# Two graph layers on one Trainium2 core: six of 128 adjacency loads cut into 120 and 8 rows, four gathers and one preparation put earlier

## The chip, the cores and the metric

The kernel runs on one core of a Trainium2 chip. The time is the device time of one execution in microseconds (us). The kernel before was run three times: 957.25, 955.73 and 954.14 us, median 955.73. One further execution was recorded by the hardware profiler; it took 955.24 us, of which 953.2 us lie between its first and its last instruction (the span). All views below are of that execution.

## The reference

N = 8192 nodes with D = 128 features. `adj` is an 8192 x 8192 float32 matrix, drawn with about two ones in a row, so it is 268 MB of which nearly all is zero. The layers need the neighbours of each node, and those are known only when the whole matrix has been read.

```python
def reference(x, adj, L0_W, L0_att, W_msg, b_msg, W_ih, W_hh, b_ih, b_hh):
    h = maximum(layernorm(x), 0)
    # layer 0: graph attention, 4 heads of 32
    wh = (h @ L0_W).reshape(n, 4, 32)
    e = leaky_relu((wh . a_src)[:, None, :] + (wh . a_dst)[None, :, :], 0.2)
    att = softmax(where(adj[..., None] > 0, e, -9e15), axis=1)
    x = x + einsum('njh,jhf->nhf', att, wh).reshape(n, -1)
    # layer 1: sum over neighbours, message, GRU cell
    h = maximum(layernorm(x), 0)
    msg = relu((adj @ h) @ W_msg.T + b_msg)
    r, z, n = gates of (msg @ W_ih.T + b_ih, h @ W_hh.T + b_hh)
    return x + (1 - z) * n + z * h
```

## The kernel before

The kernel works on tiles of 128 rows, 64 of them, in NG = 16 groups of G = 4 tiles. It has two phases.

**The stream (up to about 742 us).** SyncE (SP) loads `adj` in 128 pieces. Piece n is half of a tile's rows: 128 rows of 4096 float32, one row of 16 KB on each partition, 2 MB in all (line 507). There are four slots in `adj_in`, and piece n goes into slot n mod 4. SP issues piece n only when ScalarE (ACT) has finished with piece n-4 (line 515, semaphore `ind_done`). ACT turns each piece into an indicator (line 697, `ind`), which needs that the piece has landed (line 695: the slot's semaphore, which a whole transfer raises by 16) and that TensorE (PE) has used the piece three before. PE packs eight columns into one number (lines 965 and 968), VectorE (DVE) finds the largest of these (line 1455) and makes lists of neighbours out of them. While the pieces of group s come, DVE, PE and ACT also do three older groups' work (the attention of layer 0, its softmax, the second normalization), woven in by `body(s, ...)` on each engine. GpSimd (POOL) issues the indirect gathers that the lists ask for: `rows(s)` fetches 12 x 128 rows of 528 bytes for the attention of group s (line 569), `values(s)` fetches 9 x 128 single entries of `adj` as the edges' values (line 587), `low_rows(q)` and `high_rows(q)` fetch rows of layer 1's table `g_table` for group q (lines 597 and 606; 4 and 5 gathers). ACT writes `g_table` back to HBM group by group (line 720).

**What comes behind the last piece.** The last group's rows are gathered by `rows_of_last` (line 578): slots 0 and 1 of three tiles, then of the fourth, then slot 2 of all four, each part behind a wait for DVE's `idx_done` (indices of line 1528 and, for slot 2, line 1523). POOL then issues `values(13)`, `values(14)`, `low_rows(11)` and `low_rows(12)`, waits until all 16 blocks of `g_table` are written (semaphores `g_out`), and issues `high_rows(0)` to `high_rows(15)`, with `values(15)` ahead of `high_rows(12)` and `low_rows` 13 to 15 between the last ones. PE adds up a group's edges in `aggregate2` (lines 1188 and 1190) with matrices that DVE makes in `prepare(q)` out of the edges' rows and values (lines 1780 and 1782), and the GRU cell follows on PE, ACT and DVE (lines 1199 to 1224, 855 to 869, 1794 to 1815). SP stores each group's result (line 519).

The order on every engine is the order of the code; nothing reorders it. `edges2(15)` (lines 1650 to 1669) makes the last group's edge list and raises `idx2_done`, for which `values(15)` waits.

Of the kernel before, what the change touches and what calls it, by code (L numbers as in the profile page):

```python
# [14 lines left out]
P = 128  # L15
# [3 lines left out]
T = N // P  # L19
G = 4  # L20
NG = T // G
# [2 lines left out]
EPS = 1e-5  # L24

SLOTS = 4

# [17 lines left out]
E2 = 9  # L47
# [14 lines left out]
def gat_gru_kernel(nc, x, adj, weight, att, W_msg, b_msg, W_ih, W_hh, b_ih, b_hh, out):  # L62
    ctx = ExitStack()
    with ctx:
        def sb(name, shape, dt=F32):
            return ctx.enter_context(nc.sbuf_tensor(name, shape, dt))

        def sem(name):
            return ctx.enter_context(nc.semaphore(name))
# [39 lines left out]

        adj_in = sb("adj_in", [P, SLOTS, PIECE])  # L110
        ind = sb("ind", [P, IND + 1, N // 2], BF16)
# [223 lines left out]
        w_in = sem("w_in")  # L335
        adj_sem = [sem(f"adj_in{i}") for i in range(SLOTS)]
        iota_done = sem("iota_done")
# [122 lines left out]
        def units(m):  # L460
            a = m - 1 + (m > 2) + (m > 4) + (m > 6) + (m > 8)
            return (a, a + 1) if m in (2, 4, 6, 8) else (a,) if 1 <= m <= 12 else ()

        def landed(q):
            return 16 * SLOTS_OF[0] * (q // RING2 + 1)

# [34 lines left out]
        with nc.Block() as block:  # L501

            @block.sync
            def _(sp):
                def load(tile, half, slot):
                    a, b = CUT[half], CUT[half + 1]
                    sp.dma_start(adj_in[:, slot, 0:b - a], adj[bass.ds(tile * P, P), a:b]).then_inc(adj_sem[slot], 16)  # L507

                for c in range(0, T // XC, 2):
                    sp.dma_start(x1[:, c * XC:(c + 1) * XC, :], x_rows[:, c * XC:(c + 1) * XC, :]).then_inc(x_in[c], 16)  # L510
                for n in range(SLOTS):
                    load(n // 2, n % 2, n)
                for n in range(SLOTS, 2 * T):
                    sp.wait_ge(ind_done, n - SLOTS + 1)
                    load(n // 2, n % 2, n % SLOTS)

                for q in range(NG):
                    sp.wait_ge(fin_done, q + 1)
                    sp.dma_start(out_rows[:, q * G:(q + 1) * G, :], fin[:, q % 2]).then_inc(out_done[q % 2], 16)
                sp.wait_ge(over_ready, 1)  # L520
                general = sp.value_load(over_i[0:1, 0:1], min_val=0, max_val=1)
                for par in range(2):
                    sp.wait_ge(out_done[par], 16 * (NG // 2))
                with sp.If(general < 1):
                    sp.sem_inc(passed_pool, 1)
                with sp.Else():
                    sp.wait_ge(gen_bias_done, 1)
                    for r in (0, 32, 64):
                        sp.dma_start(b_raw[r:r + 1, 0:3 * D], b_ih.rearrange("(o d) -> o d", o=1)).then_inc(gen_bias_in, 16)
                        sp.dma_start(b_raw[r:r + 1, 3 * D:6 * D], b_hh.rearrange("(o d) -> o d", o=1)).then_inc(gen_bias_in, 16)  # L530
                        sp.dma_start(b_all[r:r + 1, 4 * D:5 * D], b_msg.rearrange("(o d) -> o d", o=1)).then_inc(gen_bias_in, 16)
                    sp.wait_ge(gen_clear, 1)
                    sp.dma_start(all_rows, wh_rows[:, :, 0:D]).then_inc(gen_all, 16)
                    sp.dma_start(child, wh_rows[:, :, D:TW]).then_inc(gen_all, 16)
                    with sp.Fori(0, T) as i:
                        sp.wait_ge(gen_tile, i + 1)
                        sp.dma_start(adj_row, adj[bass.ds(i * P, P), :]).then_inc(gen_in, 16)
                        sp.dma_start(gen_x, x[bass.ds(i * P, P), :]).then_inc(gen_in, 16)
                    sp.wait_ge(gen_tile, T + 1)
                    sp.dma_start(all_rows, g_rows).then_inc(gen_all, 16)  # L540
                    with sp.Fori(0, T) as i:
                        sp.wait_ge(gen_tile, i + (T + 1))
                        sp.dma_start(adj_row, adj[bass.ds(i * P, P), :]).then_inc(gen_in, 16)
                        sp.wait_ge(gen_final, i + 1)
                        sp.dma_start(out[bass.ds(i * P, P), :], gen_out).then_inc(gen_stored, 16)
                    sp.wait_ge(gen_stored, 16 * T)

            @block.gpsimd
            def _(pool):
# [25 lines left out]
                def rows_of_last(tiles_of, slots):  # L575
                    for t in tiles_of:
                        for k in slots:
                            nc.gpsimd.indirect_dma_start(
                                out=rows_last[:, t, k, :], out_offset=None, in_=wh_table,
                                in_offset=bass.IndirectOffsetOnAxis(ap=idx[:, (NG - 1) % 2, t, k:k + 1], axis=0),  # L580
                                bounds_check=N, oob_is_err=False,
                            ).then_inc(gathered[(NG - 1) % 2], 16)

                def values(s):
                    pool.wait_ge(idx2_done, s + 1)
                    for k in range(E2):
                        nc.gpsimd.indirect_dma_start(  # L587
                            out=val2[:, s, k:k + 1], out_offset=None, in_=adj_values,
                            in_offset=bass.IndirectOffsetOnAxis(ap=val_idx2[:, s % 2, k:k + 1], axis=0),
                            bounds_check=N * N - 1, oob_is_err=False,  # L590
                        ).then_inc(values_in[s % 2], 16)
# [45 lines left out]
                rows_of_last(range(G - 1), (0, 1))  # L637
                pool.wait_ge(idx_done, NG + 1)
                rows_of_last((G - 1,), (0, 1))
                pool.wait_ge(idx_done, NG + 2)  # L640
                rows_of_last(range(G), (2,))
                values(NG - 3)
                values(NG - 2)
                for q in range(EARLY, NG - 3):
                    low_rows(q)
# [14 lines left out]
                with pool.Else():  # L660
                    for q in range(SCAN_PRE):
                        pool.wait_ge(scan_landed[q], low_landed(q + SCAN_PRE))
                    for q in range(NG - RING2, NG):
                        pool.wait_ge(edges_landed[q % RING2], landed(q))
                    for par in range(2):
                        pool.wait_ge(g_out[par], 16 * (NG // 2))
                    pool.sem_inc(gen_clear, 1)

            @block.scalar
            def _(act):  # L670
# [19 lines left out]
                def indicate(s, t, half):  # L690
                    tile = s * G + t
                    slot = (2 * t + half) % SLOTS
                    if tile * 2 + half >= IND:
                        act.wait_ge(pack_done, tile * 2 + half - IND + 1)
                    act.wait_ge(adj_sem[slot], (s * 2 + (2 * t + half) // SLOTS + 1) * 16)
                    a, b = CUT[half], CUT[half + 1]
                    nc.scalar.activation(ind[:, (tile * 2 + half) % IND, :], adj_in[:, slot, 0:b - a].bitcast(I32), ACT.Relu, bias=1.0, scale=-1.0,  # L697
                                         accum_out=empty[:, bass.ds(tile * 2 + half, 1)]).then_inc(ind_done, 1)
# [613 lines left out]
            def _(dve):  # L1312
# [8 lines left out]
                def restart():  # L1321
                    dve.sem_clear(dve_step)
                    steps[0] = 0
# [448 lines left out]
                def prepare(q):  # L1772
                    if q >= 2:
                        dve.wait_ge(agg2_mm, q - 1)
                    dve.wait_ge(values_in[q % 2], 16 * E2 * (q // 2 + 1))
                    for h in (1, 0):
                        w = own2[:, q % 2, h]
                        for t in range(G):
                            k = 5 * h + t
                            V.tensor_scalar(w[:, t, :], iota1[:, t * P:(t + 1) * P], edge_row2[:, q, k:k + 1], val2[:, q, k:k + 1],  # L1780
                                            ALU.is_equal, ALU.mult)
                    ins = V.tensor_scalar(own2[:, q % 2, 0, G:2 * G, :].rearrange("p k r -> p (k r)"), iota1[:], edge_row2[:, q, G:G + 1],
                                          val2[:, q, G:G + 1], ALU.is_equal, ALU.mult)
                    ins.then_inc(own2_done, 1)
# [42 lines left out]
                    V.tensor_reduce(over1[:], over[:, 7:14], AX.X, ALU.max).then_inc(over_done, 1)  # L1827

                prepare(0)
                edges2(NG - 1)  # L1830
                restart()
                for q in (1, 2):
                    prepare(q)
                for q in range(NG):
                    if q == NG - 2:
                        dve.wait_ge(over_mm, 1)
# [151 lines left out]
```

## Time and profile before

| | us |
|---|---|
| median of 3 runs (lowest, highest) | 955.73 (954.14, 957.25) |
| profiled execution, its time | 955.24 |
| its span | 953.2 |
| PE, DVE, ACT, POOL busy | 690.6, 748.8, 657.5, 525.6 |
| load of a piece, issue to landing, median of 128 | 18.2 |
| chain that ended last: loads of `adj` | 49% |
| chain that ended last: ACT line 697 / POOL line 606 | 14% / 8% |

The page of a profile gives busy times by engine, then 40 slices of the span, then the chain that ended last: from the last instruction back, at each step to what released it. A share in that chain is time on the path to the end; a busy time is not. "DMA share" in a view of windows is the mean busy share of the core's 16 DMA engines, and GB/s is what they moved.

### The profile page before, as it was taken

The page shows a single profiled execution, that of the slowest core. Times are in us where ns is not written, and L with a number is a line of the kernel's source. Part 1 is how long each engine was busy: PE and PEld are TensorE (multiplying, and loading weights), DVE is VectorE, ACT ScalarE, POOL GpSimd, SP SyncE. Part 2 cuts the span into 40 slices and gives each one's busy share as a digit, 9 for nine tenths or more (in the row PEclk, how much of TensorE's full clock was granted, in tenths as well). Part 3 has the DMA queues.
Part 4 walks back from the last instruction along what each step waited for, and adds up shares of the span by engine and source line. Part 5 has one row for each costly group of instructions (what it writes and reads, how often), then busy time and mean ns, then how long its engine had stood idle before and what let it go on. Part 6 is the DMA issues. An engine that isn't in the chain of part 4 may idle for free.

```text
span 953.2 us, 12291 instructions
## 1 busy us (share of the span) xinstructions
PE 690.6 (72%) x3349; PEld 427.8 (45%) x3349; DVE 748.8 (79%) x3099; ACT 657.5 (69%) x669; POOL 525.6 (55%) x518
## 2 busy tenths in 40 slices
PE   1686765677776857676777777696868677999976
PEld 0353423445444434343454444354435474566643
DVE  8667686889878889797888888777878786898763
ACT  1786765979797878888787868787877644445522
POOL 4021166173545637373736475756677577777771
PEclk9997887988978798788787788868887579999998
DMA  9999999999999999999999999999996102333231
GB/s 293 418 418 420 420 412 405 406 409 416 412 419 408 410 399 399 407 400 408 396 408 380 405 395 404 407 400 392 388 402 238 29 5 72 72 82 83 53 77 51
DMA packets 55749, 305.49 MB, mean 320 GB/s; under 512 B 13825, under 2 KB 31442, under 8 KB 39296
## 3 DMA queue, kind: packets, MB, share of 16 engines
q1 hardware_dynamic: 27936, 274.74, 70.9%
q0 software_dynamic: 17152, 23.15, 8.5%
q10 hardware_dynamic: 10592, 6.82, 2.4%
q8 instruction: 27, 0.44, 0.2%
q14 instruction: 42, 0.34, 0.1%
HBM read 295.65 MB, written 12.71 MB: 323 GB/s over the span
## 4 chain that ended last, share of the span: by engine, by line
DMA 49%; ACT 16%; PE 10%; POOL 10%; DVE 7%; issue 5%; SPq 1%; ACTq 0%; POOLq 0%; DVEq 0%
DMA adj_in<-in_adj 49%; ACT ind L697 14%; POOL adj_in L606 8%; PE ps L968 3%; POOL adj_in L597 1%; PE ps L947 1%; POOL val L587 1%; DVE cand L1455 1%; SPq L507 1%; PE ps L1041 1%; DVE rows_in L1407 1%; PE ps L989 1%; PE ps L965 1%; ACT adj_in L747 0%; PE ps L1188 0%
## 5 line engine op out<-in xcount | busy, mean ns | idle before, releaser
L697 ACT ACTIVATE ind<-adj_in 128x4096 bf16<-128x4096 int32 x128 | 462.3, 3612 | 96.6 <-DMA adj_in<-in_adj 90.4
L968 PE MATMUL ps<-ind,bit_w 128*128 128x512 bf16 x1024 | 301.3, 439 | 65.3 <-ACT ind L697 65.1
L587 POOL DMA_INDIRECT val<-in_adj,val_idx x144 | 152.1, 1056 | 205.1 <-DVE val_idx L1669 152.1
L569 POOL DMA_INDIRECT rows_in<-wh_table,idx x180 | 193.0, 1072 | 61.8 <-issue 61.8
L968 PEld LDWEIGHTS ps<-ind,bit_w 128*128 128x128 bf16 x1024 | 110.5, 111 | 224.5 <-ACT ind L697 83.6
L1455 DVE MAX8 cand<-ps 128x8 f32<-128x256 f32 x256 | 90.9, 417 | 34.2 <-PE ps L968 33.8
L606 POOL DMA_INDIRECT adj_in<-g_table,idx x80 | 81.6, 1021 | 24.4 <-issue 24.1
L965 PE MATMUL ps<-idx_r,idx_w 128*128 128x512 bf16 x128 | 60.3, 471 | 21.4 <-ACT ind L697 21.3
L1021 PE MATMUL ps<-rows_in,ident 128*128 128x132 f32 x120 | 34.7, 385 | 47.7 <-DVE rows_in L1572 47.7
L613 POOL DMA_DIRECT2D wh_table<-rows_in x16 | 12.1, 757 | 85.8 <-DVE rows_in L1407 85.8
L1021 PEld LDWEIGHTS ps<-rows_in,ident 128*128 128x128 f32 x120 | 26.7, 274 | 54.9 <-DVE rows_in L1572 54.9
L1780 DVE TENSOR_SCALAR adj_in<-iota,edge_row,val 128x128 f32<-128x128 f32 x128 | 34.7, 360 | 8.5 <-PE ps L1190 8.5
L1635 DVE TENSOR_TENSOR list_arena<-iota,off 128x1024 bf16<-128x1024 f32 x32 | 38.0, 1228 | 0.6
L1041 PE MATMUL ps<-wT,hT 128*128 128x128 f32 x120 | 23.2, 353 | 19.4 <-ACT hT L710 19.4
L855 ACT ACTIVATE ownT<-ps,bias_in 128x512 f32<-128x512 f32 x16 | 11.0, 687 | 33.5 <-PE ps L1190 33.5
L965 PEld LDWEIGHTS ps<-idx_r,idx_w 128*128 128x128 bf16 x128 | 17.6, 137 | 34.9 <-ACT ind L697 17.3
L989 PE MATMUL ps<-cm_rest,ownT 128*128 128x70 f32 x120 | 27.7, 408 | 7.6 <-DVE cm_rest L1540 7.6
L1022 PE MATMUL ps<-rows_in,ident 128*128 128x132 f32 x120 | 31.9, 360 | 0.0
L597 POOL DMA_INDIRECT edges_more<-g_table,idx x28 | 26.6, 948 | 8.5 <-issue 8.5
L1023 PE MATMUL ps<-rows_in,ownT 128*128 128x132 f32 x120 | 30.6, 347 | 0.0
L997 PE MATMUL ps<-rest,tri 128*128 128x4 f32 x32 | 6.7, 280 | 31.5 <-DVE rest L1497 31.5
L989 PEld LDWEIGHTS ps<-cm_rest,ownT 128*128 128x128 f32 x120 | 25.5, 313 | 7.8 <-DVE cm_rest L1540 7.8
(313 smaller groups left out, 1550.4 us busy)
## 6 DMA issues: line engine op xcount, KB each, us to landing
adj_in<-in_adj SPq DMA_DIRECT2D x128, 2048.0 KB, 18.2
wh_table<-rows_in POOLq DMA_DIRECT2D x16, 264.0 KB, 8.5
out<-rows_in SPq DMA_DIRECT2D x16, 256.0 KB, 2.4
g_table<-g_buf ACTq DMA_DIRECT2D x15, 256.0 KB, 25.8
rows_in<-wh_table,idx POOLq DMA_INDIRECT x180, 6.6
val<-in_adj,val_idx POOLq DMA_INDIRECT x144
adj_in<-g_table,idx POOLq DMA_INDIRECT x100, 2.7
edges_more<-g_table,idx POOLq DMA_INDIRECT x28, 6.2
```

Of the source, the lines that this page charges most:

```text
L569: nc.gpsimd.indirect_dma_start(out=rows_in[:, s % 2, t, k, :], out_offset=None, in_=wh_table, in_offset=bass.IndirectOffsetOnAxis(ap=idx[: ...
L587: nc.gpsimd.indirect_dma_start(out=val2[:, s, k:k + 1], out_offset=None, in_=adj_values, in_offset=bass.IndirectOffsetOnAxis(ap=val_idx2[: ...
L597: nc.gpsimd.indirect_dma_start(out=low_rows_of(q)[:, k, :], out_offset=None, in_=g_table[0:HN, :], in_offset=bass.IndirectOffsetOnAxis(ap= ...
L606: nc.gpsimd.indirect_dma_start(out=edges_in[:, q % RING2, k, :], out_offset=None, in_=g_table, in_offset=bass.IndirectOffsetOnAxis(ap=idx2 ...
L697: nc.scalar.activation(ind[:, (tile * 2 + half) % IND, :], adj_in[:, slot, 0:b - a].bitcast(I32), ACT.Relu, bias=1.0, scale=-1.0, accum_ou ...
L965: nc.tensor.matmul(o, idx_w[:], idx_r[:, u * HALF:(u + 1) * HALF], start=True, stop=False)
L968: ins = nc.tensor.matmul(o, bit_w[:, b, :], ind[:, (tile * 2 + half) % IND, c0:c0 + HALF], start=False, stop=(b == BITS - 1))
L989: ins = nc.tensor.matmul(ps_c(s)[:, t].rearrange("p k c -> p (k c)"), ownT_of(s, par)[:, t, :], cm_rest[:, t].rearrange("p k c -> p (k c)" ...
L1021: nc.tensor.matmul(o, ident[:], rows_of(s)[:, t, 0, :], start=True, stop=False)
L1455: ins = V.max(cand[:, t, j * 8:(j + 1) * 8], ps[:, (t % 2) * 2 + j // 2, a:b])
L1635: V.tensor_tensor(after_off[:, h], iota[:].unsqueeze(1).to_broadcast([P, 2 * G, P]), off2[:, h].rearrange("p k g -> p (k g)").unsqueeze(2) ...
L1780: V.tensor_scalar(w[:, t, :], iota1[:, t * P:(t + 1) * P], edge_row2[:, q, k:k + 1], val2[:, q, k:k + 1], ALU.is_equal, ALU.mult)
```

## The change

There are three edits. First, the pieces 14, 34, 54, 74, 94 and 114 are loaded by two transfers: the first 120 rows, then the other 8. Each of the two raises the slot's semaphore by 16, and `piece_landed` counts them for ACT's wait. Second, the first four of the nine gathers of `values(13)` stand ahead of slot 2 of the last group's rows on POOL. Third, `prepare(1)` stands ahead of `edges2(15)` on DVE.

```diff
+WIDE = 120
+SPLIT = range(14, 2 * T, 20)
...
+        def piece_landed(n):
+            return 16 * (n // SLOTS + 1 + sum(m % SLOTS == n % SLOTS and m <= n for m in SPLIT))
...
                 def load(tile, half, slot):
                     a, b = CUT[half], CUT[half + 1]
-                    sp.dma_start(adj_in[:, slot, 0:b - a], adj[bass.ds(tile * P, P), a:b]).then_inc(adj_sem[slot], 16)
+                    if tile * 2 + half in SPLIT:
+                        sp.dma_start(adj_in[0:WIDE, slot, 0:b - a], adj[bass.ds(tile * P, WIDE), a:b]).then_inc(adj_sem[slot], 16)
+                        sp.dma_start(adj_in[WIDE:P, slot, 0:b - a], adj[bass.ds(tile * P + WIDE, P - WIDE), a:b]).then_inc(adj_sem[slot], 16)
+                    else:
+                        sp.dma_start(adj_in[:, slot, 0:b - a], adj[bass.ds(tile * P, P), a:b]).then_inc(adj_sem[slot], 16)
...
-                def values(s):
+                def values(s, slots=range(E2)):
                     pool.wait_ge(idx2_done, s + 1)
-                    for k in range(E2):
+                    for k in slots:
...
                 rows_of_last((G - 1,), (0, 1))
+                values(NG - 3, range(4))
                 pool.wait_ge(idx_done, NG + 2)
                 rows_of_last(range(G), (2,))
-                values(NG - 3)
+                values(NG - 3, range(4, E2))
                 values(NG - 2)
...
-                    act.wait_ge(adj_sem[slot], (s * 2 + (2 * t + half) // SLOTS + 1) * 16)
+                    act.wait_ge(adj_sem[slot], piece_landed(tile * 2 + half))
...
                 prepare(0)
+                prepare(1)
                 edges2(NG - 1)
                 restart()
-                for q in (1, 2):
-                    prepare(q)
+                prepare(2)
```

On SyncE the loads of `adj` stand in one run before; `in_adj` is the matrix in HBM, `adj_in` the four slots.

```order
L510 DMA x<-in_x 128x16x128 x2
L507 DMA adj_in<-in_adj 128x4096 x128
L519 DMA out<-rows_in 128x4x128 x16
```

After the change the same place reads as follows (its start and its next two cuts).

```order
L519 DMA x<-in_x 128x16x128 x2
L516 DMA adj_in<-in_adj 128x4096 x14
L513 DMA adj_in<-in_adj 120x4096
L514 DMA adj_in<-in_adj 8x4096
L516 DMA adj_in<-in_adj 128x4096 x19
L513 DMA adj_in<-in_adj 120x4096
L514 DMA adj_in<-in_adj 8x4096
```

Six pieces have become two transfers each, 134 in all; the bytes are the same.

On POOL, behind the stream, the gathers of the last group's attention rows (from `wh_table`), of the edges' values (from `in_adj`) and of layer 1's rows (from `g_table`) stand so before.

```order
L569 DMA rows_in<-wh_table,idx 128x132 x12
L578 DMA adj_in<-wh_table,idx 128x132 x12
L587 DMA val<-in_adj,val_idx 128x1 x18
L597 DMA adj_in<-g_table,idx 128x128 x8
L606 DMA adj_in<-g_table,idx 128x128 x60
```

And so after.

```order
L578 DMA rows_in<-wh_table,idx 128x132 x12
L587 DMA adj_in<-wh_table,idx 128x132 x8
L596 DMA val<-in_adj,val_idx 128x1 x4
L587 DMA adj_in<-wh_table,idx 128x132 x4
L596 DMA val<-in_adj,val_idx 128x1 x14
L606 DMA adj_in<-g_table,idx 128x128 x8
```

Four value gathers have moved from behind the last four row gathers to ahead of them. Their count is the same.

On DVE, between the end of layer 0 and the first GRU cell, the order before is this; each pair of lines 1780 and 1782 is one `prepare`, and line 1651 opens `edges2(15)`, line 1669 ends it.

```order
L1780 TENSOR_SCALAR adj_in<-iota,edge_row,val 128x128 x8
L1782 TENSOR_SCALAR adj_in<-iota,edge_row,val 128x512
L1651 TENSOR_REDUCE list_arena<-ps 128x189
...
L1669 TENSOR_TENSOR val_idx<-row_i,idx 128x9
L1322 ISA
L1780 TENSOR_SCALAR adj_in<-iota,edge_row,val 128x128 x8
L1782 TENSOR_SCALAR adj_in<-iota,edge_row,val 128x512
L1780 TENSOR_SCALAR adj_in<-iota,edge_row,val 128x128 x8
```

After the change (line numbers are ten higher) it is this.

```order
L1790 TENSOR_SCALAR adj_in<-iota,edge_row,val 128x128 x8
L1792 TENSOR_SCALAR adj_in<-iota,edge_row,val 128x512
L1790 TENSOR_SCALAR adj_in<-iota,edge_row,val 128x128 x8
L1792 TENSOR_SCALAR adj_in<-iota,edge_row,val 128x512
L1661 TENSOR_REDUCE list_arena<-ps 128x189
...
L1679 TENSOR_TENSOR val_idx<-row_i,idx 128x9
L1332 ISA
L1790 TENSOR_SCALAR adj_in<-iota,edge_row,val 128x128 x8
```

One whole `prepare` of nine instructions has gone ahead of the edge list.

## Rows read from the trace of the kernel before

**Rows 1.** The page's slices: DMA busy tenths and GB/s, 40 of 23.8 us.
```profile
DMA  9999999999999999999999999999996102333231
GB/s 293 418 418 420 420 412 405 406 409 416 412 419 408 410 399 399 407 400 408 396 408 380 405 395 404 407 400 392 388 402 238 29 5 72 72 82 83 53 77 51
```
**Rows 2.** Chain that ended last, in order of time: start, us, what.
```profile
714.31 3.72 ACT ind L697 x2
718.04 19.97 DMA adj_in<-in_adj
738.09 3.72 ACT ind L697 x2
```
**Rows 3.** Windows: busy us (count) of PE, PEld, DVE, ACT, POOL, PE clock, DMA share, GB/s.
```profile
60.00:100.00 40.00, 28.35 (x155) 18.55 (x155) 26.90 (x114) 27.08 (x29) 6.03 (x8) 0.87 1.01 419
220.00:300.00 80.00, 55.00 (x286) 34.26 (x284) 67.22 (x299) 64.58 (x59) 44.46 (x41) 0.85 1.01 414
400.00:500.00 100.00, 71.58 (x359) 44.11 (x357) 82.59 (x374) 81.99 (x71) 53.12 (x49) 0.82 1.00 402
...
600.00:700.00 100.00, 74.33 (x345) 44.49 (x346) 80.69 (x351) 78.03 (x66) 65.36 (x64) 0.76 1.00 398
```
**Rows 4.** Windows of the stream's last 21 us.
```profile
718.00:721.00 3.00, 2.93 (x7) 1.04 (x8) 2.36 (x11) 2.73 (x6) 2.39 (x3) 0.50 1.01 401
...
727.00:730.00 3.00, 3.00 (x12) 2.00 (x12) 2.83 (x15) 2.74 (x3) 2.39 (x3) 0.50 0.29 89
```
**Rows 5.** Timeline of ACT, last piece but one: start, us, line, operation [idle before <-releaser].
```profile
732.04 3.62 ACT L697 ACTIVATE ind<-adj_in 128x4096 bf16<-128x4096 int32 x1 [2.30 <-DMA adj_in<-in_adj]
```
**Rows 6.** Tile `adj_in`: durations min/median/max in ns, first and last start.
```profile
L507 SPq DMA_DIRECT2D adj_in<-in_adj x128: 327/328/6247, 3.9 to 718.0; - x128
L697 ACT ACTIVATE ind<-adj_in x128: 3599/3617/3621, 23.6 to 738.1; 128x4096 bf16<-128x4096 int32 x128
```
**Rows 7.** Timeline of POOL.
```profile
672.25 1.14 POOL L587 DMA_INDIRECT val<-in_adj,val_idx  x1 [8.11 <-DVE val_idx L1669]
...
741.64 1.00 POOL L569 DMA_INDIRECT rows_in<-wh_table,idx  x1 [0.30 <-issue]
742.94 1.00 POOL L578 DMA_INDIRECT adj_in<-wh_table,idx  x1 [0.30 <-issue]
...
752.14 0.99 POOL L578 DMA_INDIRECT adj_in<-wh_table,idx  x1 [1.71 <-DVE idx L1528]
...
760.57 0.99 POOL L578 DMA_INDIRECT adj_in<-wh_table,idx  x1 [6.14 <-DVE idx L1523]
...
800.36 0.94 POOL L597 DMA_INDIRECT adj_in<-g_table,idx  x1 [0.30 <-issue]
```
**Rows 8.** Groups of POOL from 801.6 to 935.4: busy us, mean ns, idle before.
```profile
L606 POOL DMA_INDIRECT adj_in<-g_table,idx x80 | 81.6, 1021 | 24.4 <-issue 24.1 <-DVE over_i L1838 0.3
L597 POOL DMA_INDIRECT adj_in<-g_table,idx x12 | 12.4, 1036 | 3.7 <-issue 3.7
L587 POOL DMA_INDIRECT val<-in_adj,val_idx x9 | 9.2, 1019 | 2.7 <-issue 2.7
```
**Rows 9.** Timeline of ACT's queue: the last block of `g_table`.
```profile
796.25 0.38 ACTq L720 DMA_DIRECT2D g_table<-g_buf  x1
```
**Rows 10.** DMAs issued from 796 to 800 us, KB each, median us to landing.
```profile
g_table<-g_buf ACTq DMA_DIRECT2D x1, 256.0 KB, 2.4
```
**Rows 11.** Timeline of DVE: last rows' use, then `prepare(1)`.
```profile
767.55 0.23 DVE L1537 TENSOR_TENSOR cm<-adj_in,valid 128x48 f32<-128x48 f32 x1
...
803.07 2.14 DVE L1780 TENSOR_SCALAR adj_in<-iota,edge_row,val 128x128 f32<-128x128 f32 x8
805.12 0.54 DVE L1782 TENSOR_SCALAR adj_in<-iota,edge_row,val 128x512 f32<-128x512 f32 x1
```
**Rows 12.** Timeline of PE.
```profile
805.72 2.07 PE L1188 MATMUL ps<-adj_in,ind 128*128 128x128 f32 x8 [3.14 <-DVE adj_in L1782]
...
810.93 1.16 PE L1188 MATMUL ps<-adj_in 128*128 128x128 f32 x8 [0.68 <-ACT scr L844]
```

## The prediction

> **What bounds the kernel.** I read the page's slices first. The 16 DMA engines are busy 0.9 and more in 30 of 40 slices, up to 738 us, and then fall to a few tenths [rows 1]: 128 loads of 2 MB, and behind them a tail in which DMA is not the limit. The chain of waits says the same: two passes of ACT, a load of some 20 us, two passes again, 49% of the chain being loads [rows 2]. The first pass of ACT starts at 23.6, the last at 738.1, so a piece takes (738.1 - 23.6) / 127 = 5.63 us [rows 6].
>
> Then I asked whether all 16 engines are equally loaded, since a piece has landed only when the last of its rows has. The end of the stream answers. From 718 to 721 us 401 GB/s move; from 727 to 730 it is 89 [rows 4], of which POOL's gathers (128 rows of 528 bytes in 1.30 us, the step between the starts at 741.64 and 742.94 [rows 7]) are 52. That leaves 37 GB/s for loads, where one engine's sixteenth of 401 is 25. Yet ACT gets the piece before the last at 732.0 [rows 5] and the last at 738.1 [rows 2]. So fifteen engines, or fourteen, have finished at about 727, and one or two work on for 11 us, two pieces' worth. The stream ends with the late engine, and the others have waited for it: a slot comes free only when all its rows are there. The rate shows that wait too: 419 GB/s at 60 to 100 us, 414 at 220 to 300, 402 at 400 to 500, 398 at 600 to 700 [rows 3]. Which of the 16 is late no row says.
>
> The tail from 742 us is POOL's. From 742.9 it gathers nearly without a pause to 935.3, except for 1.7 us and 6.1 us of waits for indices [rows 7]; from 801.6 on it is 101 gathers, 103.2 us busy and 30.8 us of steps between them [rows 8]. The end of the span, 953.2, hangs on the last of them.
>
> **Edit 1: 120 and 8 rows.** 128 rows on 16 engines are 8 rows an engine. How 120 rows are dealt no row shows. The dealing that I take is again 8 rows an engine, thus 15 engines with one left out, and the 8 rows one by one on eight others. Six pieces then take 6 x 5.63 = 33.8 us of work from one engine, if that is the late one. What this is worth is limited by the others. Two terms:
> - the end lag, 738.1 - 727 = 11.1 us, all of it off if all engines finish together [rows 2, 4];
> - the slowing of the others: with 415 GB/s, the middle of the early windows, in place of 400 over the 427 us from 300 to 727, 427 x 15/415 = 15.4 us [rows 3].
>
> Together 26.5, under the 33.8 taken away, so the late engine is no longer last. The eight engines that get a row more six times pay 6 x 5.63/8 = 4.2 us. Hence 22.3 us at best. The floor, if the rate does not rise at all, is 11.1 - 4.2 = 6.9 us, and with no engine relieved it is a loss (below). I take 17: nearer the ceiling, since the rate was there in the early windows, with a quarter off because the engines behind the loads get less room. In 600 to 700 us DVE is busy 80.7 of 100 us, ACT 78.0, PE 74.3 at a clock of 0.76 [rows 3]; and from 718 to 730 PE is busy without a gap at 0.50 (the lower level, 1.2 GHz), after dense work [rows 4]. A piece in 5.4 us brings DVE to 84%. It fits on average, and here and there a piece will wait. The second issue costs SP 0.33 us [rows 6]; SP waits for ACT nearly all the time, so nothing.
>
> The Trainium skill bears on the dealing. Its page "DMA: Bandwidth & Descriptors", section "Why a DMA increments its semaphore by 16 and not by 1", says that a transfer runs on the largest number of engines, up to 16, that divides its slowest dimension, and for SP's transfers on the lowest-numbered ones: 15 for 120 rows, which leaves engine 15 alone idle, and 8 for 8 rows. The same page under "Latency and other measured facts" says engines 7 and 15 are usually slower. By the first rule with 15 late the sum stands as above; with 7 late it is my slower rival. No row here tells the two apart.
>
> **Edit 2: four value gathers sooner.** POOL idles 6.14 us before 760.57, waiting for slot 2's indices [rows 7]. Four gathers of 1.30 us are 5.2 us and fit; behind them POOL is 5.2 us ahead. But ahead of `high_rows(0)` stands the wait for the last block of `g_table`: issued at 796.25 and landed 2.4 us later, at 798.65 [rows 9, 10]. POOL comes there at 801.3 now [rows 7] and would at 796.1, so only 801.3 - 798.65 = 2.65 us are gained; the rest is a new wait of 2.5 us. What is late next is ACT's table write.
>
> Edit 1 eats at this. From 672.25, when POOL's last wait on a list ends, to 742.6 POOL has no wait: 53 gathers, 70.4 us [rows 7], a fixed length. The stream from there to its end is 65.8 us and shrinks by 4% to 6%, some 3 to 4 us. So the last group's rows start that much later behind the stream's end. The first idle of 1.7 us absorbs part, the second idle is now filled, and slot 2's rows come 1 to 2 us later than they would. DVE takes them at 767.55 without any idle before [rows 11], while the last of the four gathers begins at 760.57 + 3 x 1.3 = 764.5, so it has nearly no slack, and its delay goes on to the table write. Between 0 and 2.65 us I take 1 for edit 2.
>
> **Edit 3: `prepare(1)` sooner.** It is 2.6 us of DVE (803.07 to 805.66) put ahead of `edges2(15)`, which starts 2.6 later [rows 11]. Nobody needs that list before `values(15)`, which stands behind 60 gathers of 1.32 us and thus at 881 us [rows 8]. PE's wait of 3.14 us for `prepare(1)` at 805.72 goes. But PE needs `high_rows(0)` next, whose five gathers begin at 801.6, so that PE has their sums at 810.93 [rows 12]. By itself the edit gives 0; it makes room for edit 2's gain, and without it up to 2.6 us would stay in PE's queue. The groups in the middle of the tail go at PE's, ACT's and DVE's pace, the last three at POOL's, so the end moves with POOL's start.
>
> **Sum.** 955.24 - 17 - 1 = 937.2 us against the profiled execution. That one is 0.5 us under the median 955.73, which I leave in. Forecast 937.
>
> **Rivals.**
> - *Half of it.* The loads could run at 415, but ACT, PE and DVE do not keep up: for, PE's stretch at 0.50 and DVE at over 80%; against, each has 16% of its time or more left, and a slot's wait is bridged by the three pieces in flight. The end lag goes, less the extra rows (6.9), and a third of the slowing's term (5.1), and edit 2 gives nothing: 955.2 - 12 = 943, up to 948 with the slowing's term gone.
> - *Nothing.* The late work is not a fixed engine's, or 120 rows are spread over all 16, as by 8 engines of 15 rows. Then edits 2 and 3 remain, 2.65 us: 952.6. For: no row names an engine. Against: a lag of two whole pieces at the end does not come from chance.
> - *Slower.* The late engine is among the eight that get the eight rows. It is last now; every cut adds a row to it, 0.70 us, and it has no idle time to hide it: 4.2 us, less 1 of the tail: 955.24 + 4.2 - 1 = 958.4. It decides as soon as the late engine is one of the eight. No row excludes it. Against it I hold that one engine alone is late, by two whole pieces, so it is a fixed one with something of its own to do, and that an end of the row of sixteen, where the 120 rows stop, is the likelier place for that; one in ten.
>
> **Numbers.** Likeliest case (927 to 943 by itself) 0.67, half 0.15, nothing 0.08, slower 0.10. A change under 0.3%, 2.9 us, can't be told from none. Faster 0.83, same 0.08, slower 0.09. The range of 8 in 10: from 927, where the others run at the 419 GB/s of the first window (427 x 19/419 = 19.4, so 11.1 + 19.4 - 4.2 = 26.3 for edit 1) and edit 2 gives its 2.65, to 952, which takes in the half case and leaves out most of the last two.
>
> **What would show it.** Right: the last pass of ACT at about 721 in place of 738.1; 410 GB/s and more in windows of 400 to 700 us; the fall from 400 GB/s to under 100 no more than 3 us ahead of the last landing; DVE and ACT waits that are not on loads somewhat longer. POOL's wait of 6.1 us filled by four value gathers, and `high_rows(0)` 60.9 to 63.5 us behind the start of the last pass of ACT, where it was 801.6 - 738.1 = 63.5. PE's 3.14 us gone. Wrong: the same rate as before with an end lag of 11 us or more (nothing, or slower), or the end lag gone and loads that wait for ACT's slots (half).

## The result, and the profile after

Four runs of the changed kernel took 1028.32 to 1035.49 us, median 1033.68, beside four of the kernel before on the same chip at 954.14 to 965.19, median 956.49. The ratio is 1.078, with a 95% interval of 1.074 to 1.083: the change costs 77 us. The profiled execution took 1032.98 us, its span is 1031.0.

The page's slices after (DMA busy tenths and GB/s, 40 slices of 25.8 us) answer to [rows 1].

```profile
DMA  9999999999999999998999999999799411133231
GB/s 308 413 418 370 367 407 391 411 268 401 410 391 370 304 346 380 387 326 284 388 399 404 277 352 362 396 362 282 291 392 386 134 20 52 46 91 82 57 79 47
```

The engines of DMA are as busy as before, and yet the rate has six dips, one behind each cut: to 367, 268, 304, 284, 277 and 282 GB/s. The windows of the stretches of [rows 3], and of the 18 us behind the second cut (issued at 206 us), say how deep they are (columns as there):

```profile
60.00:100.00 40.00, 26.35 (x147) 18.07 (x149) 28.39 (x119) 28.56 (x30) 6.78 (x9) 0.86 1.01 402
...
400.00:500.00 100.00, 63.20 (x301) 35.94 (x307) 71.64 (x320) 69.33 (x61) 42.85 (x41) 0.81 0.96 345
600.00:700.00 100.00, 64.28 (x314) 33.97 (x319) 71.02 (x318) 71.51 (x61) 55.95 (x54) 0.83 0.96 369
```
```profile
206.00:212.00 6.00, 5.16 (x22) 2.96 (x23) 5.59 (x25) 4.41 (x7) 4.51 (x5) 0.72 1.06 417
212.00:218.00 6.00, 1.97 (x10) 0.69 (x7) 5.35 (x24) 3.02 (x3) 4.78 (x5) 1.00 1.00 197
218.00:224.00 6.00, 5.61 (x29) 4.99 (x31) 5.52 (x28) 1.85 (x2) 4.15 (x4) 0.72 1.05 187
224.00:230.00 6.00, 2.90 (x10) 0.96 (x9) 2.73 (x12) 3.71 (x2) 0.00 (x0) 0.87 0.99 253
230.00:236.00 6.00, 2.44 (x22) 1.39 (x20) 2.04 (x10) 0.00 (x0) 0.00 (x0) 0.78 1.01 388
```

For 18 us, from 212 to 230, the engines are busy at a share of 0.99 to 1.05 and move 187 to 253 GB/s in place of some 415. What has changed is the time of a packet. From 213 to 225 us the queue q1, which carries the loads, has in the kernel before (queue: packets, MB, and the time that the packets took, as a share of 16 engines)

```profile
q1 hardware_dynamic: 323, 4.77, 94.3%
```

and in the changed one

```profile
q1 hardware_dynamic: 138, 2.00, 89.7%
```

A packet is as large (14.8 and 14.5 KB on average) and takes 16 x 12 x 0.897 / 138 = 1.25 us in place of 16 x 12 x 0.943 / 323 = 0.56 us. The chain of waits pays for it (start, us, what; to be held against [rows 2]). SP issues the second transfer of a cut, the 8 rows, at 206.44, 329.45, 451.99, 577.22 and 705.57 us.

```profile
206.44 29.88 DMA adj_in<-in_adj
236.40 3.72 ACT ind L707 x2
240.14 17.07 DMA adj_in<-in_adj
...
329.45 28.95 DMA adj_in<-in_adj
...
451.99 32.59 DMA adj_in<-in_adj
...
582.03 31.26 DMA adj_in<-in_adj
...
711.96 33.56 DMA adj_in<-in_adj
```

Each of the last five cuts has left a load of 29 to 34 us in it, where the others from 132 us on take 17 to 22. The first three of the five are the 8-row transfers themselves; the load of 582.03 is the whole piece issued next behind the fifth cut, that of 711.96 the one behind the sixth. The last pass of ACT starts at 815.1 us, 77.0 later than in [rows 6]:

```profile
L707 ACT ACTIVATE ind<-adj_in x128: 3599/3617/3622, 25.1 to 815.1; 128x4096 bf16<-128x4096 int32 x128
```

Nearly the whole loss is in the stream; the tail behind that pass is 1031.0 - 815.1 = 215.9 us, before 953.2 - 738.1 = 215.1. The end lag is not gone either: the rate falls at 804 us and the last piece is there at 815, as in [rows 4]. (Columns as in [rows 3].)

```profile
801.00:804.00 3.00, 2.69 (x15) 2.69 (x16) 2.39 (x12) 0.80 (x3) 2.39 (x3) 0.66 0.94 377
804.00:807.00 3.00, 3.00 (x12) 1.86 (x12) 2.86 (x12) 3.00 (x1) 2.39 (x3) 0.50 0.45 154
```

### The profile page after: what moved, and what is told of

It reads as the page before. It is cut to its first block, busy times and chain, and to the rows that moved or that the text cites. A ratio compares the mean times of both kernels' runs of the same rounds, so it can differ in the third digit from the quotient of the medians.

```text
span 1031.0 us, 12249 instructions
## 1 busy us (share of the span) xinstructions
PE 698.3 (68%) x3301; PEld 422.4 (41%) x3349; DVE 749.4 (73%) x3099; ACT 657.5 (64%) x669; POOL 525.8 (51%) x518
## 3 DMA queue, kind: packets, MB, share of 16 engines
q1 hardware_dynamic: 27978, 274.74, 70.8%
## 4 chain that ended last, share of the span: by engine, by line
DMA 54%; PE 18%; ACT 15%; DVE 6%; issue 4%; POOL 3%; ACTq 0%; POOLq 0%; SPq 0%; DVEq 0%
DMA adj_in<-in_adj 51%; ACT ind L707 13%; PE ps L978 3%; PE ps L1198 2%; DMA x<-in_x 2%; PE ps L1200 1%; PE ps L1225 1%; PE ps L1226 1%; PE ps L957 1%; POOL adj_in L615 1%; PE ps L1227 1%; PE ps L1209 1%; PE ps L1220 1%; DVE st L1387 1%; POOL adj_in L587 1%
## 5 line engine op out<-in xcount | busy, mean ns | idle before, releaser
L978 PE MATMUL ps<-ind,bit_w 128*128 128x512 bf16 x995 | 319.9, 463 | 97.5 <-ACT ind L707 92.9
L578 POOL DMA_INDIRECT rows_in<-wh_table,idx x180 | 189.6, 1053 | 63.3 <-issue 63.3
L978 PEld LDWEIGHTS ps<-ind,bit_w 128*128 128x128 bf16 x1024 | 114.4, 115 | 257.0 <-ACT ind L707 104.4
L615 POOL DMA_INDIRECT adj_in<-g_table,idx x80 | 81.0, 1013 | 27.4 <-issue 27.1
L975 PE MATMUL ps<-idx_r,idx_w 128*128 128x512 bf16 x109 | 53.6, 491 | 42.8 <-ACT ind L707 42.6
L1031 PE MATMUL ps<-rows_in,ident 128*128 128x132 f32 x120 | 32.8, 365 | 39.5 <-DVE rows_in L1582 39.5
L1608 DVE RECIPROCAL rs<-sd 128x4 f32<-128x4 f32 x16 | 2.8, 177 | 45.6 <-ACT sd L749 45.6
L1051 PEld LDWEIGHTS ps<-wT,hT 128*128 128x128 f32 x120 | 19.7, 249 | 30.6 <-ACT hT L720 30.6
L606 POOL DMA_INDIRECT edges_more<-g_table,idx x28 | 27.4, 978 | 8.5 <-issue 8.5
L1032 PE MATMUL ps<-rows_in,ident 128*128 128x132 f32 x120 | 29.7, 338 | 0.0
L1198 PE MATMUL ps<-adj_in 128*128 128x128 f32 x168 | 22.9, 284 | 8.8 <-DMA adj_in<-g_table,idx 8.8
```

The costliest lines, as they stand in the source:

```text
L578: nc.gpsimd.indirect_dma_start(out=rows_in[:, s % 2, t, k, :], out_offset=None, in_=wh_table, in_offset=bass.IndirectOffsetOnAxis(ap=idx[: ...
L615: nc.gpsimd.indirect_dma_start(out=edges_in[:, q % RING2, k, :], out_offset=None, in_=g_table, in_offset=bass.IndirectOffsetOnAxis(ap=idx2 ...
L975: nc.tensor.matmul(o, idx_w[:], idx_r[:, u * HALF:(u + 1) * HALF], start=True, stop=False)
L978: ins = nc.tensor.matmul(o, bit_w[:, b, :], ind[:, (tile * 2 + half) % IND, c0:c0 + HALF], start=False, stop=(b == BITS - 1))
L1031: nc.tensor.matmul(o, ident[:], rows_of(s)[:, t, 0, :], start=True, stop=False)
L1051: ins = nc.tensor.matmul(ps_tr(s)[:, t, :], h2T_of(s)[:, t, :], wT[:, 0, :], start=True, stop=True)
```

## The experiments

All kernels start from the changed one. Differences in us are against the median of the runs of the kernel before on the same chip; the brackets behind a ratio are its 95% interval.

### Which edit costs it: no cut

```diff
-SPLIT = range(14, 2 * T, 20)
+SPLIT = ()
```

> Edits 2 and 3 alone, no piece is cut. Theory A (the cut transfers themselves run at half rate and the late engine is not relieved by them): the whole loss is the cuts', so this is the kernel before less 0 to 2.65 us, 953 to 956. Theory B (part of the loss comes from the later order on POOL or DVE): over 958.

Measured: 954.15 us (951.12 to 961.5) beside 956.57, ratio 0.999 (0.997 to 1.002). Edits 2 and 3 alone make no difference that can be measured. By the medians this kernel is 2.4 us under the one before, so the cuts cost 77.2 + 2.4 = 79.6 us, 13.3 each. The 2.4 is itself within the noise (the interval of the ratio allows 3 us less to 2 us more than before), and where it is used below the small costs are uncertain by as much. The slices (of 23.8 us) have only two small dips, the fifth and the eighth, which [rows 1] do not have:

```profile
GB/s 300 412 417 420 347 418 405 366 413 418 409 416 411 416 415 410 417 403 403 410 395 405 400 399 397 395 403 387 387 401 303 36 7 72 72 84 84 49 82 48
```

The last pass of ACT is at 740.1 and the span ends at 952.2, so the tail is 212.1 us, 3.0 shorter than before. POOL's timeline goes with it (as [rows 7]): slot 2 is taken up with 0.73 us of idle time in place of 6.14, and `high_rows(0)` starts 60.5 us behind the last pass of ACT, before 63.5.

```profile
761.91 0.99 POOL L587 DMA_INDIRECT adj_in<-wh_table,idx  x1 [0.73 <-DVE idx L1533]
...
800.62 1.17 POOL L615 DMA_INDIRECT adj_in<-g_table,idx  x1 [3.72 <-issue]
```

### What of a cut costs it: two transfers, or fewer than 128 rows

The same six pieces are cut by columns, in two transfers of 128 rows and 8 KB each:

```diff
-    sp.dma_start(adj_in[0:WIDE, slot, 0:b - a], adj[bass.ds(tile * P, WIDE), a:b])
-    sp.dma_start(adj_in[WIDE:P, slot, 0:b - a], adj[bass.ds(tile * P + WIDE, P - WIDE), a:b])
+    c = (a + b) // 2
+    sp.dma_start(adj_in[:, slot, 0:c - a], adj[bass.ds(tile * P, P), a:c])
+    sp.dma_start(adj_in[:, slot, c - a:b - a], adj[bass.ds(tile * P, P), c:b])
```

> The same six pieces as two transfers each, but cut by columns: twice 128 rows of 2048. Theory A (what costs is how fewer than 128 rows are dealt to engines and to the SBUF's partitions): 0 to 2 us over the kernel without cuts, no window of the stream under 380 GB/s. Rival (two transfers on one slot, their issue or their two landings cost 13 us a piece): about 1030 again.

Measured: 955.65 us, ratio 0.998 (0.996 to 1.001). A second transfer, its issue and its second count of the semaphore cost nothing that can be measured. Then two other cuts by rows:

```diff
-WIDE = 120
+WIDE = 64
```

> The six pieces as 64 and 64 rows, so that all sixteen engines have four rows in each and none is left out. Theory A (each engine takes consecutive rows, and then two engines write to one port at a time): packets of 1.2 us in place of 0.61 in the six pieces, windows at about 200 GB/s there, 1025 to 1050 us. Rival (the loss is due to the dealing on 15 or 8 engines, with one idle): within 5 us of no cut.

Measured: 1022.45 us, ratio 1.068 (1.065 to 1.071).

```diff
-WIDE = 120
+WIDE = 112
```

> The six pieces as 112 and 16 rows: seven and one row an engine. Theory A (ports): with seven consecutive rows an engine fewer engines fall on one port than with eight, so the loss is smaller than with 120 and 8 but not nothing: 970 to 1010. Rival (any split by rows costs the same): 1030. Rival (only a count that sixteen does not divide costs): 955.

Measured: 1014.75 us, ratio 1.060 (1.057 to 1.063). These three ran on one chip with the kernel without a cut (954.15), so 64 and 64 rows cost 68.3 us, 11.4 a cut, and 112 and 16 rows 60.6 us, 10.1 a cut. The trace records every landing that raises a slot's semaphore. For piece 14 there are 32 of them in each of these two kernels, 16 for each transfer, thus one an engine, so an engine that is left out or has a row more is not what costs. Fewer than 128 rows in a transfer into SBUF is.

### When does a cut cost: one early, one late

```diff
-SPLIT = range(14, 2 * T, 20)
+SPLIT = (14,)
```

> Edits 2 and 3 and one cut alone, piece 14, where all engines are still level (the late engine is 1 to 2 us behind). Theory A (a cut's rows run at half rate while an engine is at them; each engine pays when it comes to them, and the late engine, 8 to 10 us behind from piece 60 on, pays a second time while the others are at theirs): 5 to 7 us, thus 959 to 961. Rival (every cut costs the same, 78 / 6 = 13 us): 967.

Measured: 961.65 us (958.52 to 966.8), ratio 1.003 (1.000 to 1.007).

```diff
-SPLIT = range(14, 2 * T, 20)
+SPLIT = (94,)
```

> Edits 2 and 3 and one cut alone, piece 94, where the late engine is some 8 us behind. Theory A (paid twice there): 10 to 15 us, 964 to 969, clearly more than the kernel with piece 14 cut. Rival (the same for each cut): equal to that kernel within 2 us. Rival (each cut makes the next dearer): 960.

Measured: 972.85 us (967.65 to 974.63), ratio 1.012 (1.002 to 1.021). The two ran side by side and their runs do not overlap. Against the kernel without a cut (2.4 us under the one before) piece 14 costs 3.4 + 2.4 = 5.8 us and piece 94 costs 14.6 + 2.4 = 17.0. Firm is that the late cut costs more, by 11.2 us between the medians; that the early one costs anything is not clear of the noise by the times alone (0.997 to 1.002 without a cut, 1.000 to 1.007 with it), but two windows of it at 222 and 229 GB/s in place of some 415 come to 12 x (1 - 225.5/415) = 5.5 us. The windows of the kernel with piece 14 cut:

```profile
100.00:106.00 6.00, 6.00 (x26) 3.30 (x26) 1.14 (x5) 1.97 (x3) 0.00 (x0) 0.63 0.97 222
106.00:112.00 6.00, 3.31 (x22) 2.34 (x20) 4.66 (x19) 4.82 (x6) 1.52 (x2) 0.94 0.99 229
112.00:118.00 6.00, 6.00 (x20) 3.43 (x20) 1.73 (x8) 4.38 (x4) 0.00 (x0) 0.50 1.03 422
```

And those of the kernel with piece 94 cut:

```profile
540.00:546.00 6.00, 1.72 (x14) 1.42 (x12) 3.30 (x15) 1.63 (x1) 4.48 (x6) 0.84 1.10 186
546.00:552.00 6.00, 3.40 (x16) 3.40 (x17) 2.38 (x14) 2.67 (x4) 4.78 (x5) 0.50 0.87 216
552.00:558.00 6.00, 6.00 (x19) 2.79 (x19) 5.17 (x20) 4.18 (x3) 4.71 (x5) 0.52 1.03 385
558.00:564.00 6.00, 2.68 (x19) 1.91 (x17) 4.20 (x18) 0.01 (x1) 4.55 (x5) 1.00 0.99 364
564.00:570.00 6.00, 2.24 (x6) 0.88 (x7) 4.47 (x26) 4.01 (x5) 4.48 (x6) 0.55 0.78 244
```

Early there is one dip. Late there are two: 12 us at about 200 GB/s, then 385 and 364, and 24 us after the first a second one, in which the share is 0.78 and so some engines have nothing to do. Most engines pass through the cut in the first dip, and wait for the late one in the second. The landings show it. A cut has 23, as 15 engines for the 120 rows and 8 for the 8 rows would give. With piece 94 cut, 21 of its landings come up to 550.4 us and two at 563.0 and 563.9, and ACT's pass, which frees the slot, starts at 563.99. With piece 14 cut, all 23 come within 6 us, from 106.4 to 111.8. In the changed kernel the two last landings of piece 34 are 7 us behind the others, those of piece 54 come at 357.5 and 358.4 where the other 21 are there by 346.2, and at piece 114 the lag is 14.5 us.

Whether it is the lag, or cuts that throw one another out of step, was asked by six cuts close together, ahead of the lag:

```diff
-SPLIT = range(14, 2 * T, 20)
+SPLIT = range(6, 18, 2)
```

> Six cuts of 120 and 8 rows as in the changed kernel, but of the pieces 6, 8, 10, 12, 14 and 16, while the 16 engines are still nearly level. Theory: a cut costs 7 us when the engines are level (as piece 14 alone did) and about twice that when one of them is 8 us and more behind, since the others pay when they are in the cut and the late one pays again when it comes to it. Then six early cuts cost about 45 us: 999 us, ratio 1.045. Rival: a cut costs 13 us on average whenever there are six of them, because each throws the engines out of step for the next: 1033 us, ratio 1.08.

Measured: 1009.18 us (1004.42 to 1012.92), ratio 1.055 (1.052 to 1.059), so 51.7 + 2.4 = 54 us, 9.0 a cut. That is neither the 7 of the theory nor the 13 of the rival; it lies nearer the theory. Cuts close together cost more than one alone (5.8), and less than six spread over the whole stream (13.3). How much of the rest is the lag's no run separates: the cuts build up a lag themselves, for the last landing of piece 6 comes 1.4 us behind the one before it, and the last two of piece 16 come 3.8 us and more behind the others. In the slices (of 25.1 us) the rate stays low from the third to the seventh and is whole again behind them:

```profile
GB/s 300 415 277 264 271 235 311 387 309 419 415 411 417 406 422 413 409 402 400 411 396 395 406 399 408 395 391 385 376 389 402 73 13 53 61 82 82 58 79 51
```

### Where the crowding is: reading, the shape, or writing into SBUF

First the reading. The cuts' source rows were laid one behind the other:

```diff
+    adj_halves = adj.rearrange("i (h j) -> (i h) j", h=2)
...
-    adj[bass.ds(tile * P, WIDE), a:b]
+    adj_halves[bass.ds((tile * 2 + half) * P, WIDE), :]
-    adj[bass.ds(tile * P + WIDE, P - WIDE), a:b]
+    adj_halves[bass.ds((tile * 2 + half) * P + WIDE, P - WIDE), :]
```

> The cuts of 120 and 8 rows stay, but their source rows lie one behind the other: 128 half rows of 16 KB that are contiguous in HBM, in place of rows 32 KB apart. (The cut pieces thus hold other parts of the matrix, so some edges are others, and the tests that bound the lists are opened; the number of instructions and the bytes stay.) Theory A, the crowding is where the rows are written: two engines at a time write to one group of partitions, because with fewer than 128 rows each engine takes neighbouring partitions. Then nothing changes: about 1033 us, 1.08 of before, 187 to 270 GB/s in the cuts. Rival B, the crowding is where they are read: neighbouring engines then read 8 rows of 32 KB apart, 256 KB, in place of 4 rows, 128 KB, and hit the same banks. With the source packed the distance is 128 KB as in the whole transfers, and the cost goes: about 955 us, 400 GB/s in the cuts.

Measured: 1033.99 us, ratio 1.080 (1.076 to 1.084), and in its windows

```profile
212.00:218.00 6.00, 1.90 (x8) 0.70 (x8) 5.36 (x30) 2.35 (x5) 4.60 (x5) 0.92 1.05 235
218.00:224.00 6.00, 3.79 (x18) 3.79 (x19) 5.54 (x21) 3.81 (x4) 3.59 (x3) 0.51 1.05 200
```

The cut pieces of this kernel hold other parts of the matrix, so it does not compute the layers, and it leaves out the tests that bound its lists; bytes and number of instructions are the same. Its time is that of the changed kernel (1.080 and 1.078), so the distance of the rows in HBM has no part in the loss. Then the shape. Six transfers of 128 rows, and in another kernel of 120, were added from HBM to HBM, with no cut:

```diff
-SPLIT = range(14, 2 * T, 20)
+SPLIT = ()
+EXTRA = 128     # 120 in the other kernel
...
+        spare = nc.dram_tensor("spare", [128, N], F32, kind="Internal").ap()
...
+                    if n % 20 == 14:
+                        sp.wait_ge(spare_in, 16 * (n // 20))
+                        sp.dma_start(spare[0:EXTRA, 0:4096], adj[0:EXTRA, 0:4096]).then_inc(spare_in, 16)
```

> No cut; behind the pieces 14, 34, 54, 74, 94 and 114 one further transfer of 128 rows of 16 KB (2 MB, the first tile's left half) from HBM to an unused tensor in HBM. The measure for the next kernel: 6 pieces' worth of work for all engines, 6 x 5.63 = 34 us behind the 954 without a cut: 988 us, ratio 1.034, if a row takes an engine as long from HBM to HBM as to SBUF.

Measured: 984.97 us (982.18 to 989.86), ratio 1.029 (1.024 to 1.034): (27.4 + 2.4) / 6 = 5.0 us each, near a piece's 5.63.

> The same with 120 rows in place of 128, so a transfer dealt as the first part of a cut is, but without SBUF at its end. Theory A, the crowding is on the way into SBUF: from HBM to HBM nothing crowds, and 120 rows cost what 128 do or a little less, 980 to 988 us. Rival C, a transfer of fewer than 128 rows is slow by its shape, wherever it goes (its descriptors, or the engines that wait for one another): it then costs about 7 us more a piece, as the first cut does, and more where the late engine lags, so 1030 us or more.

Measured: 983.7 us (979.29 to 986.71), ratio 1.026 (1.022 to 1.030): 4.8 us each. The windows behind its second added transfer, issued at 210.8, have no dip:

```profile
214.00:220.00 6.00, 2.04 (x9) 0.70 (x8) 5.28 (x30) 3.02 (x5) 4.78 (x5) 1.00 1.03 415
220.00:226.00 6.00, 4.10 (x18) 4.11 (x19) 5.62 (x23) 6.00 (x3) 4.78 (x5) 0.55 0.99 404
226.00:232.00 6.00, 5.77 (x41) 3.53 (x40) 4.58 (x20) 5.97 (x6) 0.62 (x1) 0.88 1.03 409
```

120 rows from HBM to HBM run at full rate, 120 rows from HBM to SBUF do not. What is left is the way into SBUF. The landings of these added transfers show the late engine too: of the 15 of the last one, issued at 670.3, 14 come from 684.5 to 686.3 and one at 695.8. An engine that was left out of all 120 rows would leave no such landing, so the late engine takes part in them.

### Which engine is late

25 transfers of a few rows were added, HBM to HBM, one behind every fifth piece, with no cut. The edit is as above with `n % 5 == 4` and `spare_in` counted to 400; only the number of rows differs.

```diff
+EXTRA = 8       # 7, 4 and 2 in the other kernels
```

> No cut; edits 2 and 3; 25 extra transfers of 8 rows of 16 KB from HBM to HBM, one behind every fifth piece, whose data nobody uses. Each gives one row of work to each engine that takes part. Theory L (the late engine is one of the first eight, as two late landings in each cut piece of the changed kernel suggest): the stream is longer by 25 x 0.61 to 0.70, 15 to 18 us, thus 969 to 973. Rival (the late engine is one of the last eight, and the first eight have idle time for it): under 960.

> The same with 7 rows in place of 8, so that one engine fewer takes part. If the late engine is the eighth, it is spared: within 5 us of the kernel without extra transfers, 954 to 959, and the kernel with 8 rows is over 10 us longer than this. If it is one of the first seven, both cost the same, 15 to 18 us. If it is one of the last eight, neither costs anything.

Measured: 971.52 us with 8 rows (ratio 1.011, 1.002 to 1.021) and 971.79 with 7 (1.011, 1.003 to 1.022).

> No cut; 25 further transfers of 4 rows of 16 KB, HBM to HBM, one behind every fifth piece, in place of the 8 and 7 rows of the two kernels before this. Each row goes to an engine of its own. If the late engine is among the four that get a row, the time is as with 7 and 8 rows, 971 us, 1.011 of before. If it is one of the three others, its own work is unchanged and the added rows fall to engines that have room: 955 to 957 us, ratio 1.000. Theory: the late one is the engine that also carries the instruction fetches, and nothing says where in the first seven it stands; I give 0.6 to the first four, which is four in seven.

> The same with 2 rows. 971 us (1.011) if the late engine is among the first two, 955 to 957 us if not. Read with the run of 4 rows it places the late engine in the first two, the next two, or the three behind.

Measured, on one chip: 971.3 us with 4 rows (ratio 1.018, 1.013 to 1.022), 954.63 with 2 (0.998, 0.995 to 1.000). The added bytes go down with the rows, but the time does not, until it falls at once by 16.7 us between 4 rows and 2. So one of the engines that take the third and fourth row is the late one, and a row from HBM to HBM costs it 16.7 / 25 = 0.67 us, while two others bear 25 rows for nothing. The landings of the last added transfer say it directly. With 8 rows seven come up to 728.0 us and one at 739.6, with 7 rows six up to 727.9 and one at 738.1, with 4 rows three up to 727.3 and one at 737.6; with 2 rows the two come at 713.5 and 717.3, and none is 10 us behind. So exactly one engine is late, it is in the first four and not in the first two. "Third or fourth" is by the order in which engines join as the rows go up; no row names an engine.

## Why the prediction was wrong

**What bounds the kernel: right.** The stream sets the time, and one engine is behind the others. In the kernel before, 15 landings of the last piece come from 726.0 to 728.5 us and the sixteenth at 738.0, so "fifteen engines, or fourteen" is fifteen. 25 rows added to the late one cost 16.7 us; 25 added to each of two others, nothing.

**The dealing: right in its counts, wrong in the engine.** A cut has 23 landings, and the added transfers of 120 and of 8 rows have 15 and 8, as I took them. But the late engine is the third or fourth in order, so it is not the one left out: it is in both transfers, and its two landings are the two late ones of each cut from piece 34 on. This is the condition of my rival *Slower*, to which I gave one in ten, with the argument that an end of the row is the likelier place. No row bore that out. So the 22.3 us that the sum had to gain at best were not there to be gained.

**The price of a cut: here the sum failed.** Forecast and rivals all let the rows of a cut move at the full rate and counted only whose rows they are: "every cut adds a row to it, 0.70 us", 4.2 us in all. The row was priced right (0.67 measured, from HBM to HBM). The other 79.6 - 6 x 0.67 = 75.6 us come from transfers of fewer than 128 rows into SBUF, in which a packet takes 1.25 us in place of 0.56. That alone decides the sign: even the six cuts made early cost 54 us, more than twice what the sum had to gain. My bounds took no loss from that into account, though the trace of before showed no transfer of its size with fewer than 128 rows, and so left its rate open on both sides.

The Trainium skill has the rule, and I did not weigh it. Its page "SBUF — State Buffer" says under "Door 1: The DMA port swizzle (why `[64,N]` ≈ `[32,N]`)" that a port serves two groups of four partitions 32 apart, and under "Can I just issue two DMAs to hit both halves?": "The only way to hit all 16 ports is one transfer spanning all 128 partitions." The page "DMA: Bandwidth & Descriptors", section "The descriptor swizzle", adds that in a transfer over 128 partitions each engine writes one port of its own. By this, engines that take eight neighbouring rows of the 120 each would write two to a port; no row shows which rows an engine takes. The runs agree with it: about half the rate in the dips for 120 and 8, for 64 and 64 (195 to 235 GB/s from 212 to 224 us) and for 112 and 16 rows (206 to 233), none lost for two transfers of 128 rows, and none where SBUF is not written. An estimate from the table of ports in the Trainium skill's page "SBUF — State Buffer", with engines at one port sharing it, neighbouring rows for each engine and 0.65 us a row (16 engines then move 403 GB/s), gives 8.5, 5.2 and 3.6 us for the three cuts with all engines level; measured are 13.3, 11.4 and 10.1 with the late engine in them. The order is the same, the sizes are not, and for the first kind where the engines are level 5.8 is measured in place of 8.5. That it is ports, and not something else on the way into SBUF, no view shows.

**The lag makes it dearer: not foreseen.** A cut costs 5.8 us alone and early, 17.0 alone and late, when the late engine's landings come 13 us behind the others'.

**Edit 2: right without the cuts, not with them.** By itself it was to gain 2.65 us with a new wait of 2.5; without the cuts, edit 3 beside it, it gained 3.0 with a wait of 3.72 (one profiled execution of each kernel). In the changed kernel I took 1 us; `high_rows(0)` starts at 877.45 - 815.1 = 62.4 us behind the last pass of ACT, 1.1 sooner than before. The reason is another one than mine, though, since the stream did not shrink: one of slot 2's gathers took 2.56 us in place of 1.00. And the 1.1 us do not reach the end: the tail is 215.9 us, where it was 215.1.

```profile
837.14 2.56 POOL L587 DMA_INDIRECT adj_in<-wh_table,idx  x1 [0.31 <-issue]
...
877.45 1.43 POOL L615 DMA_INDIRECT adj_in<-g_table,idx  x1 [3.34 <-issue]
```

In the kernel without a cut the gain of the tail does not show in the median, since a median of 12 runs is not known to 3 us; the profiled stream was 2.0 us longer there.

**Edit 3: right, as far as is shown.** PE's wait of 3.14 us [rows 12] is gone, and the wait for `high_rows(0)` stands in its place. No run has this edit alone.

```profile
878.73 1.05 PE L1198 MATMUL ps<-adj_in,ind 128*128 128x128 f32 x8
880.56 1.16 PE L1198 MATMUL ps<-adj_in,ind 128*128 128x128 f32 x8
886.30 1.15 PE L1198 MATMUL ps<-adj_in 128*128 128x128 f32 x8 [2.86 <-DMA adj_in<-g_table,idx]
```

No kernel here beats the one before by more than can be measured; the nearest are that without a cut (0.999) and those with cuts by columns and with 25 transfers of 2 rows (0.998 each).

## What to carry to other kernels

Load into SBUF with transfers over all 128 partitions, and if a load must be cut, cut it by columns: six cuts by rows in 128 loads cost 8% here, the same cuts by columns nothing. A DMA engine that is behind shows in the landings of one transfer, and which it is in order can be found by adding transfers of few rows and looking for the step in the time; cut a transfer to relieve it only once it is known to be the one that is left out. And where a change brings a transfer of a shape that the trace does not have, its rate is unknown for the whole piece and not only for the rows that move to another engine.

## What was not expected of the hardware

- The busy share of the DMA engines stays at 0.99 to 1.05 while the rate falls from 417 to 187 GB/s, so the share alone does not show the loss. Over the whole execution the same 274.74 MB take 0.708 x 1031.0 = 730 us of 16 engines, and 0.711 x 952.2 = 677 us without a cut:

```profile
q1 hardware_dynamic: 27978, 274.74, 70.8%
```
```profile
q1 hardware_dynamic: 27936, 274.74, 71.1%
```

- 25 times two rows of 16 KB, put on two of the engines, cost nothing (0.998), and two rows more 16.7 us: they have that much room because they wait for one.
- The late engine is level at first and falls behind: in the kernel before, the last landing of piece 14 is 1.5 us behind the one before it, that of piece 54 6.9 and that of the last piece 9.5. Why stays open; that it carries the instruction fetches, as the expectation for 4 rows supposes, no row shows. Nothing that was run takes work away from it.
